# Two mask buffers for four, output staged by halves, expert weights expanded tile by tile

## The chip, the cores and the metric

The kernel runs on the 8 cores of one Trainium2 chip. Each core works alone on 2048 of the 16384 token rows and reads all weights itself; nothing is exchanged between cores. The metric is the device time of the slowest core in microseconds. Engines are named as in the profile: PE is TensorE (matmuls and transposes), DVE is VectorE, ACT is ScalarE, POOL is GpSimd, SP is SyncE. In this kernel POOL and SP compute nothing; they issue transfers. ACT issues some too.

## The reference

Two layers with a layernorm behind each. The first is a linear layer whose weight is kept or zeroed in blocks of 32 x 32, the second a linear layer with a mixture of eight rank-16 adapters, two of which are chosen for each token.

```python
# x: (16384, 4096); all of it float32
bm  = mask.reshape(128, 32, 128, 32).sum(axis=(1, 3)) > 0
w   = (weight.reshape(128, 32, 128, 32) * bm[:, None, :, None]).reshape(4096, 4096)
x   = layernorm(x + x @ w.T + bias)

probs = softmax(x @ Wr.T)                       # 8 experts
topk_p, topk_i = top_k(probs, 2)
wsel  = scatter(topk_p / sum(topk_p))           # (T, 8), two entries a row
h     = einsum('ti,eri->ter', x, A)             # rank 16
lora  = einsum('ter,te,eor->to', h, wsel, Bm) * 2.0
out   = layernorm(x + x @ Wb.T + bias2 + lora)
```

## The kernel before

**Tiling.** A core's 2048 rows are worked on in three chunks of 768, 768 and 512 rows (six, six and four tiles of 128). A chunk lies in SBUF twice: `xnat`, rows on partitions, and `x1t`, transposed, as the matmuls need it. For each chunk there are two calls of `layer_pass`, one for each layer. A pass runs over 16 column blocks `nci` of 256 output columns. For each block it needs the transposed weights of 256 x 4096 in one of the two buffers `wtb`, and then, for each tile, runs a bias matmul L475 and 32 matmuls L480 into a PSUM bank. VectorE adds the bank onto `xnat` (L500) and gathers layernorm statistics (L504).

**Weights.** In chunk 0 the weights are made: POOL loads 128 weight rows (`gen_subtile`, into one of two buffers `wstg`), in the first layer VectorE multiplies them by the expanded mask `q2full` (L412), TensorE transposes them (L433), ScalarE evicts them into `wtb` (L446). SP writes the finished block to the scratch tensor `wts`. Chunks 1 and 2 load the blocks from `wts` on SP's queue.

**The mask.** `maskpipe_a(ntt)` is for 128 mask rows, in two halves of 2048 columns. For each half POOL loads it into one of four buffers `mstg` (line 329 chooses it, line 334 waits until the reduction that last read it is done), and VectorE reduces 32 columns to one (L348). `maskpipe_b(ntt)` makes `q2full` from it with two small matmuls. Row groups 0 to 7 go through `maskpipe_a` before the first column block. After that block `nci` calls, behind its own matmuls and epilogues, `maskpipe_b` for two row groups and `maskpipe_a` for the groups 2 nci + 8 and 2 nci + 9 (lines 569 to 575), as long as there are any, so in blocks 0 to 11.

**What sets the order.** Each engine runs its instructions in the order in which the program emits them, and waits on semaphores. So POOL's queue in the first pass is, block after block: two weight loads (each waits for the transposes of the load before in its buffer), a bias load, four mask loads. VectorE's is: two multiplies, the epilogues of six tiles, the small steps of `maskpipe_b`, four reductions.

**Between the layers.** For each tile of the chunk: `ln_apply` scales the first half of the row on ScalarE and the second on VectorE, in place; `transpose_tile` makes `x1t` again (transposes L609, copies L620 on VectorE); `router_tile` computes the eight logits, picks two experts in nine small dependent steps on VectorE and writes the tile's weights, transposed, into 128 columns of `wselt` (L823). After the last tile L862 expands all of `wselt` from 8 to 128 partitions with a matmul against `e16b`, in pieces of at most 512 columns through the PSUM bank `pRE`, and L871 copies them to `wsele`. L883 computes the adapters' hidden values into `pH`, L895 multiplies them by `wsele`.

**Behind the second layer.** `ln_apply` with `write_out` scales a tile and writes it, in four quarters of 1024 columns. The even quarters go through ScalarE and `outstg[0]` and are written by ScalarE's own queue, the odd ones through VectorE and `outstg[1]` and SP's queue. Each quarter waits until the last write from its buffer has landed. If the next chunk has a tile with this number, POOL then loads it over the old one (`xnat<-xin`, it waits for both engines' last quarter), and `transpose_tile` transposes it. VectorE's quarters of the next tile stand behind these copies L620 in its queue. The first weight load of the next chunk stands on SP's queue behind all of its writes.

Of the kernel before, what the change touches and what calls it, by code (L numbers as in the profile page):

```python
# [39 lines left out]
def build_program(t_core, chunk_sizes):  # L40
# [33 lines left out]
    with contextlib.ExitStack() as st:  # L74
# [31 lines left out]
        def sdma(q, dst, src):  # L106
# [18 lines left out]
        bmft = sbuf("bmft", [128, KT * 128], BF16)  # L125
        wrt = sbuf("wrt", [128, KT * E], BF16)
        wstg = [sbuf("wstg0", [128, D], BF16), sbuf("wstg1", [128, D], BF16)]
        mstg = [sbuf(f"mstg{i}", [128, D // 2], BF16) for i in range(4)]
        bs2t = [sbuf(f"bs2t{i}", [128, 128], F32) for i in range(4)]
        bm4t = [sbuf("bm4t0", [4, 128], BF16), sbuf("bm4t1", [4, 128], BF16)]  # L130
        q2full = sbuf("q2full", [128, KT * 128], BF16)
        outstg = [sbuf("outstg0", [128, D // 4], F32),
                  sbuf("outstg1", [128, D // 4], F32)]
        g_t = sbuf("g_t", [128, maxchunk], BF16)
        wselt = sbuf("wselt", [E, maxchunk], BF16)
        wsele = sbuf("wsele", [128, maxchunk], BF16)
# [29 lines left out]
        def _(sc):  # L166
# [10 lines left out]
            "pt_free": [None, None],  # L177
            "pt_i": 0,
            "wstg_free": [None, None],
            "mstg_free": [0, 0, 0, 0],  # L180
            "maskpipe_free": [0, 0],
            "wtb_free": [None, None],
            "wtb_scrw": [None, None],
# [142 lines left out]
        def maskpipe_a(ntt):  # L326
            s4 = ntt % 4
            for hf in range(2):
                sl = (ntt * 2 + hf) % 4
                gres = [None]  # L330

                @block.gpsimd
                def _(g, ntt=ntt, hf=hf, sl=sl):
                    if state["mstg_free"][sl]:
                        g.wait_ge(sV.h, state["mstg_free"][sl])
                    gres[0] = gdma(
                        g, mstg[sl][:, :],
                        mask[ntt * 128:(ntt + 1) * 128,
                             hf * (D // 2):(hf + 1) * (D // 2)])
                gs, gv = gres[0]  # L340

                @block.vector
                def _(v, hf=hf, sl=sl, s4=s4, gs=gs, gv=gv,
                      bf2=(bs2_free[s4] if hf == 0 else None)):
                    v.wait_ge(gs.h, gv)
                    if bf2 is not None:
                        v.wait_ge(bf2[0].h, bf2[1])
                    sV.inc(v.tensor_reduce(  # L348
                        bs2t[s4][:, hf * 64:(hf + 1) * 64].unsqueeze(2),
                        mstg[sl][:, :].rearrange("p (kb j) -> p kb j", j=32),  # L350
                        AX, ALU.add))
                state["mstg_free"][sl] = sV.n
# [325 lines left out]
        def ln_apply(i, write_out=None, t0=0):  # L678
            pd = state["prep_done"][i]
            if write_out is not None:  # L680
                ofree = state.setdefault("outstg_free", [None, None])
                for qt in range(4):
                    k = qt % 2
                    ob = outstg[k]
                    of = ofree[k]
                    if qt % 2 == 0:
                        @block.scalar
                        def _(sc, i=i, pd=pd, qt=qt, ob=ob, of=of):
                            if qt == 0:
                                sc.wait_ge(sV.h, pd)  # L690
                            if of is not None:
                                sc.wait_ge(of[0].h, of[1])
                            sC.inc(sc.activation(  # L693
                                ob[:, :],
                                xnat[:, i * D + qt * 1024:
                                     i * D + (qt + 1) * 1024],
                                AF.Identity, bias=nmbt[:, i:i + 1],
                                scale=rstdt[:, i:i + 1]))
                            sc.wait_ge(sC.h, sC.n)
                            sdma(sc,  # L700
                                 write_out[t0 + i * 128:t0 + (i + 1) * 128,
                                           qt * 1024:(qt + 1) * 1024],
                                 ob[:, :])
                        ofree[k] = (sSs[(gidx2[0] - 1) % NS],
                                    sSs[(gidx2[0] - 1) % NS].n)
                    else:
                        @block.vector
                        def _(v, i=i, pd=pd, qt=qt, ob=ob, of=of):
                            if qt == 1:
                                v.wait_ge(sV.h, pd)  # L710
                            if of is not None:
                                v.wait_ge(of[0].h, of[1])
                            sV.inc(v.tensor_scalar(  # L713
                                ob[:, :],
                                xnat[:, i * D + qt * 1024:
                                     i * D + (qt + 1) * 1024],
                                rstdt[:, i:i + 1], nmbt[:, i:i + 1],
                                ALU.mult, ALU.add))
                        vv = sV.n
                        hres = [None]  # L720

                        @block.sync
                        def _(sy, i=i, qt=qt, ob=ob, vv=vv):
                            sy.wait_ge(sV.h, vv)
                            hres[0] = hdma(
                                sy,
                                write_out[t0 + i * 128:t0 + (i + 1) * 128,
                                          qt * 1024:(qt + 1) * 1024],
                                ob[:, :])
                        ofree[k] = hres[0]  # L730
                return [(sC, sC.n), (sV, sV.n)]
            else:
                @block.scalar
# [101 lines left out]
        for c, chunk in enumerate(chunk_sizes):  # L835
# [3 lines left out]
            layer_pass(0, c, nt, None)  # L839
            attn_done_v = sV.n  # L840

            for i in range(nt):
                apw = ln_apply(i)
                x2t_i = transpose_tile(i, apw)
                router_tile(i, i % 2, x2t_i)
            state["x1t_ready"] = sV.n
            wselt_done = sV.n

            hws = []
            off = 0  # L850
            while off < chunk:
                w_ = min(512, chunk - off)
                hws.append((off, w_))
                off += w_
            for off, w_ in hws:
                @block.tensor
                def _(t, off=off, w_=w_, wd=wselt_done,
                      pref=state["pre_free"]):
                    t.wait_ge(sV.h, wd)
                    if pref:  # L860
                        t.wait_ge(sV.h, pref)
                    sT.inc(t.matmul(pRE[:, 0:w_], e16b[0:E, :],  # L862
                                    wselt[0:E, off:off + w_],
                                    start=True, stop=True))
                state["wsel_free"] = sT.n
                tv = sT.n

                @block.vector
                def _(v, off=off, w_=w_, tv=tv):
                    v.wait_ge(sT.h, tv)  # L870
                    sV.inc(v.tensor_copy(wsele[:, off:off + w_],  # L871
                                         pRE[:, 0:w_]))
                state["pre_free"] = sV.n
            wsele_done = sV.n

            for off, w_ in hws:
                @block.tensor
                def _(t, off=off, w_=w_, phf=state["ph_free"]):
                    if phf:
                        t.wait_ge(sV.h, phf)  # L880
                    mm = None
# [15 lines left out]
                                           wsele[:, off:off + w_], ALU.mult))  # L897
                state["ph_free"] = sV.n
            g_done = sV.n
            state["x1t_ready"] = wselt_done  # L900

            layer_pass(1, c, nt, g_t, lora_gate=(sV, g_done))
            state["g_free"] = sT.n
# [67 lines left out]
```

## Time and profile before

| | us |
|---|---|
| median of 3 runs | 3230.58 |
| lowest, highest | 3226.74, 3311.98 |
| the profiled execution | 3226.74 |
| its span on the slowest core (core 3) | 3225.2 |
| spans of all cores | 3199.0 to 3225.2 |
| PE busy | 2407.2 (75%) |
| DVE busy | 933.3 (29%) |
| ACT busy | 336.5 (10%) |
| POOL busy | 107.5 (3%) |

All rows are from core 3 in one execution, with times in microseconds from the start of its span. Busy shares are means over stages that have different limits: in the first pass, to about 935 us, the weights are made, and PE is busy for less of the time than in the later ones. Landing times are from the issue of a transfer to its completion. A releaser after "<-" is what ended an engine's idle time.

### The profile page before, as it was taken

Reading aid. Unit: us, or ns where it says so; the run is one execution under the profiler, and the core shown is the slowest. Engines: PE = TensorE matmul, PEld = TensorE weight load, DVE = VectorE, ACT = ScalarE, POOL = GpSimd, SP = SyncE. Lnnn points to the kernel's source line nnn. Section 1 sums busy time; section 2 is a strip of 40 time slices with the busy share of each in tenths; the row PEclk is TensorE's granted clock in tenths of the full one; section 3 lists DMA queues with packets and bytes.
Section 4 is the critical chain, followed back from the end, with each engine's and each line's share of the span. In section 5 each row is a group of like instructions: output and inputs, shape, how many; then the busy total and the mean of one; then the engine's idle time right before and its main releaser. Section 6 shows DMA issues by size and latency. Waiting matters only on the chain.

```text
span 3225.2 us, 49429 instructions; the slowest of 8 cores (3199.0 to 3225.2 us)
## 1 busy us (share of the span) xinstructions
PE 2407.2 (75%) x21109; PEld 1948.3 (60%) x21109; DVE 933.3 (29%) x1653; ACT 336.5 (10%) x385; POOL 107.5 (3%) x190
## 2 busy tenths in 40 slices
PE   1275656657766888888429999779999349988994
PEld 1154544545654677676318888558888238866884
DVE  1735354453342111111212222432222212232222
ACT  0011110101121212212100000100000100000001
POOL 2100000000000000000000000000000000000000
PEclk6587878778877999999659999879999679988997
DMA  9875665755422564564463232203332454542553
GB/s 101 136 158 106 133 128 113 150 101 116 106 54 54 115 151 107 123 143 107 143 160 94 82 108 82 81 24 86 93 98 82 128 162 135 147 123 56 145 142 141
DMA packets 268865, 364.01 MB, mean 113 GB/s; under 512 B 39138, under 2 KB 174306, under 8 KB 258274
## 3 DMA queue, kind: packets, MB, share of 16 engines
q1 hardware_dynamic: 209210, 224.44, 24.0%
q0 software_dynamic: 54832, 119.63, 22.8%
q10 hardware_dynamic: 4608, 16.78, 1.3%
q8 instruction: 170, 2.79, 0.4%
q14 instruction: 45, 0.37, 0.0%
HBM read 377.69 MB, written 102.76 MB: 149 GB/s over the span
## 4 chain that ended last, share of the span: by engine, by line
PE 70%; DMA 9%; DVE 8%; ACT 7%; issue 5%; POOL 0%; DVEq 0%; ACTq 0%; SPq 0%; POOLq 0%
PE pmm L480 59%; ACT wtb L446 6%; DMA xnat<-xin 4%; PE pmm L475 3%; PE pT L609 3%; DVE bs2t L348 3%; DVE wstg L412 2%; DMA out<-outstg 2%; PE pT L433 2%; PE pH L883 1%; DMA wstg<-bm 1%; PE pmm L489 1%; DMA wtb<-wts 1%; DMA wstg<-w 1%; DMA mstg<-mask 1%
## 5 line engine op out<-in xcount | busy, mean ns | idle before, releaser
L480 PE MATMUL pmm<-wtb,x1t 128*128 128x256 bf16 x16384 | 1924.4, 277 | 0.0
L480 PEld LDWEIGHTS pmm<-wtb,x1t 128*128 128x128 bf16 x16384 | 1584.7, 99 | 260.0 <-issue 2.3
L500 DVE SCALAR_TENSOR_TENSOR xnat<-pmm,xnat 128x256 bf16<-128x256 f32 x512 | 217.6, 425 | 1754.5 <-PE pmm L489 895.6
L433 PE MATMUL pT<-ident,wstg 128*128 128x128 bf16 x2048 | 179.9, 246 | 260.5 <-DVE wstg L412 189.5
L446 ACT ACTIVATE wtb<-pT 128x1024 bf16<-128x1024 bf16 x256 | 247.7, 1021 | 1192.3 <-PE pT L433 1191.1
L433 PEld LDWEIGHTS pT<-ident,wstg 128*128 128x128 bf16 x2048 | 145.7, 111 | 293.6 <-issue 289.8
L609 PE MATMUL pT<-ident,xnat 128*128 128x128 bf16 x1024 | 117.2, 303 | 227.3 <-DMA xnat<-xin 190.7
L609 PEld LDWEIGHTS pT<-ident,xnat 128*128 128x128 bf16 x1024 | 99.8, 138 | 244.2 <-issue 241.9
L504 DVE BATCH_NORM_STATS2 bnbt<-xnat 128x6 f32<-128x256 bf16 x512 | 218.7, 427 | 53.5 <-DVE xnat L500 0.9
L475 PE MATMUL pmm<-wtb,ones 1*128 1x256 bf16 x512 | 142.8, 279 | 77.2 <-ACT wtb L446 50.2
L475 PEld LDWEIGHTS pmm<-wtb,ones 1*128 1x128 bf16 x512 | 46.4, 91 | 183.3 <-issue 183.3
L662 ACT ACTIVATE stdt<-vpe 128x1 f32<-128x1 f32 x32 | 6.5, 203 | 1417.5 <-DVE vpe L655 1417.5
L348 DVE TENSOR_REDUCE bs2t<-mstg 128x64 f32<-128x2048 bf16 x64 | 142.5, 2278 | 6.5 <-DMA mstg<-mask 6.5
L620 DVE COPY x1t<-pT 128x1024 bf16<-128x1024 bf16 x128 | 88.3, 692 | 191.6 <-PE pT L609 191.5
L412 DVE TENSOR_TENSOR wstg<-wstg,q2full 128x4096 bf16<-128x4096 bf16 x32 | 140.1, 4418 | 2.9 <-DMA wstg<-w 2.9
L489 PE MATMUL pmm<-bmft,g_t 128*128 128x256 bf16 x256 | 69.8, 273 | 0.0
L693 ACT ACTIVATE outstg<-xnat,nmbt,rstdt 128x1024 f32<-128x1024 bf16 x32 | 39.7, 1239 | 138.9 <-DMA out<-outstg 138.9
L381 PE MATMUL pWT<-bm4t,e4b 4*128 4x128 bf16 x32 | 7.1, 223 | 57.7 <-DVE bm4t L373 57.7
L94 POOL DMA_DIRECT2D mstg<-mask x64 | 34.0, 532 | 468.4 <-DVE bs2t L348 426.6
L94 POOL DMA_DIRECT2D xnat<-xin x16 | 8.5, 538 | 1119.4 <-ACT outstg L693 924.1
L713 DVE TENSOR_SCALAR outstg<-xnat,rstdt,nmbt 128x1024 f32<-128x1024 bf16 x32 | 25.9, 810 | 63.1 <-DMA out<-outstg 63.1
L816 PE MATMUL pWT<-ident,wselb 128*8 128x128 bf16 x16 | 4.2, 265 | 53.0 <-DVE wselb L806 53.0
(56 smaller groups left out, 361.5 us busy)
## 6 DMA issues: line engine op xcount, KB each, us to landing
wts<-wtb SPq DMA_DIRECT2D x32, 2112.0 KB, 16.1
mstg<-mask POOLq DMA_DIRECT2D x64, 512.0 KB, 8.0
wstg<-w POOLq DMA_DIRECT2D x32, 1024.0 KB, 10.1
wstg<-wb POOLq DMA_DIRECT2D x32, 1024.0 KB, 9.6
xnat<-xin POOLq DMA_DIRECT2D x16, 1024.0 KB, 11.5
out<-outstg SPq DMA_DIRECT2D x32, 512.0 KB, 2.8
out<-outstg ACTq DMA_DIRECT2D x32, 512.0 KB, 3.7
wstg<-am POOLq DMA_DIRECT2D x1, 1024.0 KB, 10.7
```

What stands on the lines that cost most here:

```text
L94: q.dma_start(dst, src).then_inc(s.h, 16)
L348: sV.inc(v.tensor_reduce(bs2t[s4][:, hf * 64:(hf + 1) * 64].unsqueeze(2), mstg[sl][:, :].rearrange("p (kb j) -> p kb j", j=32), AX, ALU.add))
L412: sV.inc(v.tensor_tensor(wstg[sl][:, :].rearrange("p (kb j) -> p kb j", j=32), wstg[sl][:, :].rearrange("p (kb j) -> p kb j", j=32), q2ful ...
L433: mm = t.transpose(pT[k][:, j * 128:(j + 1) * 128], wstg[sl2][:, kt * 128:(kt + 1) * 128], ident[:, :])
L446: sC.inc(sc.activation(wtb[slw][:, :].rearrange("p (kt n) -> p kt n", n=NCW) [:, gp * 8:(gp + 1) * 8, sub * 128:sub * 128 + 128], pT[kk][: ...
L475: t.matmul(pmm[bk][:, 0:NCW], ones1[0:1, :], wtb[sl][0:1, KT * NCW:KT * NCW + NCW], start=True, stop=False)
L480: mm = t.matmul(pmm[bk][:, 0:NCW], x1t[:, kt * maxchunk + i * 128: kt * maxchunk + (i + 1) * 128], wtb[sl][:, kt * NCW:(kt + 1) * NCW], st ...
L489: mm = t.matmul(pmm[bk][:, 0:NCW], lora[:, i * 128:(i + 1) * 128], bmft[:, nci * NCW:(nci + 1) * NCW], start=False, stop=True)
L500: sV.inc(v.scalar_tensor_tensor(sl_ap, pmm[bk][:, 0:NCW], 1.0, sl_ap, ALU.mult, ALU.add))
L504: sV.inc(v.bn_stats(bnbt[:, i * 96 + nci * 6:i * 96 + (nci + 1) * 6], sl_ap))
L609: mm = t.transpose(pT[k][:, j * 128:(j + 1) * 128], xnat[:, i * D + kt * 128:i * D + (kt + 1) * 128], ident[:, :])
L620: sV.inc(v.tensor_copy(x1t[:, :].rearrange("p (kt t) -> p kt t", t=maxchunk) [:, gp * 8:(gp + 1) * 8, i * 128:(i + 1) * 128], pT[kk][:, :] ...
```

## The change

It has three parts.

1. `mstg` has two buffers in place of four. A mask half uses buffer `(ntt * 2 + hf) % 2`, so that each half has one buffer of its own, and its load waits for the reduction of the same half of the row group before.
2. `outstg` has two buffers of 2048 columns in place of 1024 (the memory is that of the two mask buffers). A tile is scaled and written in two halves, one by ScalarE, one by VectorE and SP, with one write each.
3. The expansion of `wselt` to `wsele` is done tile by tile: a matmul of 128 columns behind each `router_tile`, into a quarter of `pH` in place of `pRE`, and one copy for each four tiles or the rest. The hidden matmuls L883 now wait for the last of these copies, since they write the same bank.

```diff
-        mstg = [sbuf(f"mstg{i}", [128, D // 2], BF16) for i in range(4)]
+        mstg = [sbuf(f"mstg{i}", [128, D // 2], BF16) for i in range(2)]
-        outstg = [sbuf("outstg0", [128, D // 4], F32),
-                  sbuf("outstg1", [128, D // 4], F32)]
+        outstg = [sbuf("outstg0", [128, D // 2], F32),
+                  sbuf("outstg1", [128, D // 2], F32)]
-            "mstg_free": [0, 0, 0, 0],
+            "mstg_free": [0, 0],
-                sl = (ntt * 2 + hf) % 4
+                sl = (ntt * 2 + hf) % 2
@@ ln_apply, with write_out
-                for qt in range(4):
-                    k = qt % 2
...
+                @block.scalar
+                def _(sc, i=i, pd=pd, of=of0):
+                    sc.wait_ge(sV.h, pd)
+                    if of is not None:
+                        sc.wait_ge(of[0].h, of[1])
+                    sC.inc(sc.activation(
+                        outstg[0][:, :],
+                        xnat[:, i * D:i * D + 2048],
+                        AF.Identity, bias=nmbt[:, i:i + 1],
+                        scale=rstdt[:, i:i + 1]))
+                    sc.wait_ge(sC.h, sC.n)
+                    sdma(sc,
+                         write_out[t0 + i * 128:t0 + (i + 1) * 128, 0:2048],
+                         outstg[0][:, :])
...
+                @block.vector
+                def _(v, i=i, pd=pd, of=of1):
...
+                    sV.inc(v.tensor_scalar(
+                        outstg[1][:, :],
+                        xnat[:, i * D + 2048:i * D + 4096],
...
+                @block.sync
+                def _(sy, i=i, vv=vv):
+                    sy.wait_ge(sV.h, vv)
+                    hres[0] = hdma(
+                        sy,
+                        write_out[t0 + i * 128:t0 + (i + 1) * 128, 2048:4096],
+                        outstg[1][:, :])
@@ between the layers, behind router_tile
+                @block.tensor
+                def _(t, i=i, wt_v=wt_v, ph_evac=ph_evac):
+                    t.wait_ge(sV.h, wt_v)
+                    if ph_evac:
+                        t.wait_ge(sV.h, ph_evac)
+                    sT.inc(t.matmul(
+                        pH[:, (i % 4) * 128:(i % 4 + 1) * 128],
+                        e16b[0:E, :],
+                        wselt[0:E, i * 128:(i + 1) * 128],
+                        start=True, stop=True))
+                tv = sT.n
+                if i % 4 == 3 or i == nt - 1:
+                    g0 = (i // 4) * 4
+                    @block.vector
+                    def _(v, i=i, g0=g0, tv=tv):
+                        v.wait_ge(sT.h, tv)
+                        sV.inc(v.tensor_copy(
+                            wsele[:, g0 * 128:(i + 1) * 128],
+                            pH[:, 0:(i + 1 - g0) * 128]))
...
-                    sT.inc(t.matmul(pRE[:, 0:w_], e16b[0:E, :],
-                                    wselt[0:E, off:off + w_],
-                                    start=True, stop=True))
...
-                    sV.inc(v.tensor_copy(wsele[:, off:off + w_],
-                                         pRE[:, 0:w_]))
```

## Rows read from the trace of the kernel before

**Rows 1.** The page's chain that ended last, its shares by line.

```profile
PE pmm L480 59%; ACT wtb L446 6%; DMA xnat<-xin 4%; PE pmm L475 3%; PE pT L609 3%; DVE bs2t L348 3%; DVE wstg L412 2%; DMA out<-outstg 2%; PE pT L433 2%; PE pH L883 1%; DMA wstg<-bm 1%; PE pmm L489 1%; DMA wtb<-wts 1%; DMA wstg<-w 1%; DMA mstg<-mask 1%
```

**Rows 2.** The same chain in time (start, us, what): first and last reductions.

```profile
203.43 6.66 DVE bs2t L348 x3
...
764.63 6.66 DVE bs2t L348 x3
```

**Rows 3.** Timeline (start, us, engine, line, operation, idle before) of one block.

```profile
454.34 8.86 DVE L348 TENSOR_REDUCE bs2t<-mstg 128x64 f32<-128x2048 bf16 x4
457.22 0.55 POOL L94 DMA_DIRECT2D mstg<-mask  x1 [30.85 <-DVE bs2t L348]
459.40 0.53 POOL L94 DMA_DIRECT2D mstg<-mask  x1 [1.64 <-DVE bs2t L348]
...
463.11 8.75 DVE L412 TENSOR_TENSOR wstg<-wstg,q2full 128x4096 bf16<-128x4096 bf16 x2
...
472.27 0.53 POOL L94 DMA_DIRECT2D wstg<-w  x1 [7.95 <-PE pT L433]
...
477.65 5.33 PE L480 MATMUL pmm<-wtb,x1t 128*128 128x256 bf16 x32
...
483.13 3.67 PE L480 MATMUL pmm<-wtb,x1t 128*128 128x256 bf16 x32
```

**Rows 4.** Landings: masks issued at 204.12, 457.22, 459.40; w issued at 472.27.

```profile
DMA to landing us min/median/max: 5.4/5.4/5.4
...
DMA to landing us min/median/max: 7.0/7.0/7.0
...
DMA to landing us min/median/max: 7.1/7.1/7.1
...
DMA to landing us min/median/max: 8.5/8.5/8.5
```

**Rows 5.** Timeline of the start: reductions, multiplies and loads.

```profile
115.77 2.29 DVE L348 TENSOR_REDUCE bs2t<-mstg 128x64 f32<-128x2048 bf16 x1 [1.00 <-DMA mstg<-mask]
...
140.18 0.53 POOL L94 DMA_DIRECT2D mstg<-mask  x1 [2.15 <-PE pWT L381]
...
140.74 1.08 POOL L94 DMA_DIRECT2D wstg<-w  x2
...
150.29 2.29 DVE L348 TENSOR_REDUCE bs2t<-mstg 128x64 f32<-128x2048 bf16 x1 [0.73 <-DMA mstg<-mask]
...
156.67 4.43 DVE L412 TENSOR_TENSOR wstg<-wstg,q2full 128x4096 bf16<-128x4096 bf16 x1 [1.18 <-DMA wstg<-w]
...
162.83 4.43 DVE L412 TENSOR_TENSOR wstg<-wstg,q2full 128x4096 bf16<-128x4096 bf16 x1 [1.73 <-DMA wstg<-w]
```

**Rows 6.** Windows: stretch, engines' busy time, clock, DMA share, GB/s.

```profile
140.00:157.00 17.00, 2.71 (x10) 0.64 (x9) 11.28 (x12) 0.00 (x0) 3.70 (x7) 0.50 1.04 167
```

**Rows 7.** The chain in time at the first chunk boundary.

```profile
1559.86 1.24 ACT outstg L693
...
1567.45 12.23 DMA xnat<-xin
...
1584.46 0.81 DVE outstg L713
1585.39 2.82 DMA out<-outstg
...
1589.72 11.62 DMA xnat<-xin
...
1654.05 10.51 DMA xnat<-xin
```

**Rows 8.** Timeline between the layers: ScalarE's apply of 2048 columns.

```profile
956.99 2.08 ACT L736 ACTIVATE xnat<-xnat,nmbt,rstdt 128x2048 bf16<-128x2048 bf16 x1
```

**Rows 9.** The chain at the second boundary, and windows of the tail.

```profile
2612.97 2.65 DMA out<-outstg
...
3188.00:3222.00 34.00, 0.00 (x0) 0.00 (x0) 6.27 (x8) 9.34 (x8) 0.00 (x0) 0.50 0.62 247
```

**Rows 10.** Timeline behind the last router tile of chunk 0.

```profile
1003.51 0.58 PE L862 MATMUL pRE<-wselt,e16b 8*128 8x512 bf16 x1 [0.57 <-DVE wselt L823]
...
1005.04 0.36 PE L862 MATMUL pRE<-wselt,e16b 8*128 8x256 bf16 x1 [0.94 <-DVE wsele L871]
```

More of the change, by code:

```diff
@@ L681, in ln_apply @@
                 ofree = state.setdefault("outstg_free", [None, None])
-                for qt in range(4):
-                    k = qt % 2
[L684 to L730, printed above, removed]
@@ new lines, in ln_apply @@
+                of0, of1 = ofree[0], ofree[1]
+                @block.scalar
[12 more added lines that the diff above has]
+                         outstg[0][:, :])
@@ new lines, in ln_apply @@
+                ofree[0] = (sSs[(gidx2[0] - 1) % NS],
+                            sSs[(gidx2[0] - 1) % NS].n)
+                @block.vector
+                def _(v, i=i, pd=pd, of=of1):
+                    v.wait_ge(sV.h, pd)
+                    if of is not None:
+                        v.wait_ge(of[0].h, of[1])
+                    sV.inc(v.tensor_scalar(
+                        outstg[1][:, :],
+                        xnat[:, i * D + 2048:i * D + 4096],
+                        rstdt[:, i:i + 1], nmbt[:, i:i + 1],
+                        ALU.mult, ALU.add))
@@ L731, in ln_apply @@
+                vv = sV.n
+                hres = [None]
+                @block.sync
[5 more added lines that the diff above has]
+                        outstg[1][:, :])
+                ofree[1] = hres[0]
                 return [(sC, sC.n), (sV, sV.n)]
@@ L840, in build_program @@
             attn_done_v = sV.n
+            ph_evac = state["ph_free"]
             for i in range(nt):
@@ L845, in build_program @@
                 router_tile(i, i % 2, x2t_i)
+                wt_v = sV.n
+                @block.tensor
[17 more added lines that the diff above has]
+                            pH[:, 0:(i + 1 - g0) * 128]))
+                    ph_evac = sV.n
             state["x1t_ready"] = sV.n
-            wselt_done = sV.n
+            wsele_done = sV.n
             hws = []
@@ L856, in _ @@
                 @block.tensor
-                def _(t, off=off, w_=w_, wd=wselt_done,
-                      pref=state["pre_free"]):
+                def _(t, off=off, w_=w_, phf=state["ph_free"],
+                      wd=wsele_done):
                     t.wait_ge(sV.h, wd)
-                    if pref:
-                        t.wait_ge(sV.h, pref)
-                    sT.inc(t.matmul(pRE[:, 0:w_], e16b[0:E, :],
-                                    wselt[0:E, off:off + w_],
-                                    start=True, stop=True))
[L865 to L870, printed above, removed]
-                    sV.inc(v.tensor_copy(wsele[:, off:off + w_],
-                                         pRE[:, 0:w_]))
[L873 to L878, printed above, removed]
                     if phf:
@@ L899, in build_program @@
             g_done = sV.n
-            state["x1t_ready"] = wselt_done
+            state["x1t_ready"] = wsele_done
             layer_pass(1, c, nt, g_t, lora_gate=(sV, g_done))
```

## The prediction, made before the changed kernel ran

> **What bounds the kernel now.** I began with the page's chain that ended last, to see on what the end of the span depends. It is TensorE work for the greater part, but the reader is to see three small shares in it that the change touches: the mask reductions L348 with 3%, the landings of out<-outstg with 2%, and xnat<-xin with 4% [rows 1]. Then I took the same chain in order of time, to see where L348 stands. It stands there 12 times, once for each of the first 12 column blocks of chunk 0's first pass, always on the chain [rows 2]. Then I read the timeline of one such block, to see what stands around it. Four reductions run back to back without a wait, both multiplies L412 follow without a wait, and then come the transposes, so that the matmuls start 23.3 us after the first reduction (477.65 - 454.34) [rows 3]. So in this pass VectorE's reductions, multiplies and the transposes are served one after the other, and TensorE idles. What keeps this stretch so short is that all its data is there: the next masks are issued while the four reductions run, and the next block's w at 472.27, some 40 us before its multiply. Last I read landing times and the chain at the chunk boundaries [rows 4 to 9].
>
> The sum is made against the profiled execution: 3226.7 us, a span of 3225.2. The median of the runs is 3230.6, 4 us more, which changes nothing below. A difference of about 2%, 65 us, is what a measurement of this kernel can tell from none.
>
> **Two mask buffers for four, in a block.** Mask halves go into buffers by number, one half each. With four buffers all four halves of a batch (two row groups, call them a and b, halves 1 and 2) are prefetched. With two, a1 and a2 are prefetched, b1 may be issued only after the reduction of a1, b2 after a2. POOL's queue is in order, and behind b2 stand both w loads of the next block, its bias load and the following masks. So w, which had 40 us of slack, is now issued in the middle of the critical stretch. This is the heart of the change in time. Work it out from the first reduction as zero:
> - a1 and a2 are reduced by 2.2 and 4.4. POOL issues 0.67 us after a reduction ends (457.22 is 2.88 after 454.34), so b1 at 2.9 and b2 at 5.1 [rows 3].
> - A mask issued there lands 7.0 and 7.1 us later [rows 4]. b1 lands at 9.9 and b2 at 12.2, and the reductions run 10.0 to 12.2 and 12.3 to 14.5.
> - Both w loads are issued right behind b2, at 5.6 and 6.2. The trace has this very burst once, at the start: a mask issued at 140.18, two w loads at 140.74. They land in order, each 6.2 us after the one before (a reduction at 150.29, then multiplies at 156.67 and 162.83, the first waits on w) [rows 5], with the DMA engines at a share of 1.04 [rows 6]. So the first w lands at 12.2 + 6.2 = 18.4 and the second at 24.7.
> - Multiplies of 4.4 us run 18.5 to 22.9 and 24.8 to 29.2. Today the second one ends at 17.5 (463.11 + 8.75 - 454.34). The rest (transposes, evictions, matmuls) moves as it is. So a block is longer by 11.7 us, and 12 blocks by 140 us.
>
> Bounds: if a mask lands in 5.4 us, as one did at 204 [rows 4], and w never makes a multiply wait after the first (a w alone lands in 8.5 us), the reductions end at 12.8, the multiplies run 14.5 to 23.3, and a block costs 5.8 us, 70 us in all. If both w loads share the engines and land together at 24.7, the multiplies end at 33.6 and a block costs 16.1, 193 us in all. I take the middle value, since the burst in the trace is exactly that case. The bias load lands at about 25, before the matmuls at 35, and costs nothing. If it came late it would cost at most its lateness.
>
> **Two mask buffers, at the start.** Sixteen halves are reduced before the first block. Today they are limited by the engines: from the 5th at 115.77 to the 16th at 150.29, 3.1 us each [rows 5]. With two buffers a pair takes 0.67 + 7.0 + 0.1 + 2.3 = 10.0 us, and refills begin with the 3rd half, which starts at the same 115.8 or so. The 16th starts six pairs and one half later, at 178, and w, queued behind the last mask, moves with it: +28 us. With 5.4 for 7.0 it is +18. I take 28. Both parts together: +168, between +88 and +221. Nothing hides either: TensorE has nothing else to do in both places.
>
> **Output in halves for quarters.** At a boundary the chain of a tile runs through apply, wait for the buffer's write, apply, then xnat<-xin, behind which the transposes stand, and VectorE's next apply is behind their copies.
> - First tile: from 1559.86 to the xin issue at 1567.45 are 7.6 us [rows 7]. After: one apply of 2048 on ScalarE, about 2.3 us (2 x 1.24 less a fixed part; the bf16 form of 2048 takes 2.08 [rows 8]), and 0.6 to the issue. This saves 4.7.
> - Other tiles: 1584.46 to 1589.72 are 5.3 us. After: one apply of 1.6 (2 x 0.81) and 0.6. This saves 3.0. The first boundary saves 4.7 + 5 x 3.0 = 19.7, the second 4.7 + 3 x 3.0. Its last two tiles load nothing: four applies and three waits of 2.9 become two of 1.6 and one wait of about 4.2 (2.9 and 1.3 for the other 512 KB), which saves 4.4. Together 18.1.
> - Against it: more is being written while xin loads. A load of the same size lands in 8.5 us alone [rows 4] and in 10.51 with one 512 KB write just ahead of it, in 11.62 with more of them around it [rows 7]. The write ahead is now 1 MB, and ScalarE's is 1 MB as well. I take 1.8 us on each of ten loads, 18 us, between 0.5 and 3.5. The next pass's first weight load, behind the last write on SP, loses 1.3 at each boundary, 2.6.
> - The tail: 8 MB are written in 34 us, with the engines at a share of 0.62 [rows 9], so 2 MB take 5.3 us of them. Today a quarter on ScalarE costs 1.24 + 2.7 + 0.2, eight times. After, four rounds of 2.3 + 0.2 and a write, which takes 4.0 (2.65 [rows 9] and 1.3 more) if it is alone and 6.7 if both halves are in flight. I take 5.1, so 30.4 for 34: -4, between -8 and +2.
>
> Together -21, between -45 and +5. One rule of the Trainium skill bears on the third point. The trace shows the slowed load with its writes around it, 11.62 for 8.5 [rows 4, 7]. "DMA: Bandwidth & Descriptors", section "Queues, rings and completion order", says that each DMA engine serves the queues with work in turn, packet by packet; by that rule writes of SP and ScalarE delay POOL's load wherever they overlap, larger writes all the more, and the trace agrees.
>
> **The expert weights, a tile at a time.** Each tile adds one small matmul. It lies under VectorE's next apply, for TensorE would wait for that anyway. The copy of 512 columns (0.69) with its wait moves from under the big pH matmuls onto VectorE's chain at tile 3: +1.2. At the end a matmul of 512, a copy and one of 256 (1003.51 to 1005.33, as the pH matmuls start behind the one at 1005.04 [rows 10]) shrink to a small matmul and a copy of 256: -0.7. In the chunk of four tiles the copy of 512 is the last: +0.6. In all +1.6, and within 0 to 4.
>
> **Sum.** 168 - 21 + 1.6 = +148.6, and 3226.7 + 148.6 = 3375 us, 4.5% above the median.
>
> **Rivals.**
> - The w loads share the engines instead of landing in order (16.1 a block): 28 + 193 - 21 + 1.6 = +202, 3429 us. Against it speaks the burst at the start, which landed in order. Chance 0.07.
> - The longer idle stretch lowers TensorE's granted clock for more of what follows. The first matmul group after the gap takes 5.33 us where later ones take 3.67 [rows 3], so the clock is already low at that point. A second slow group and slow transposes would cost 3 us a block: +36 on top, 3411 us. Since today's gap of 14 us already ends in a slow group, I give it 0.08.
> - The other side, not slower: refills are so quick that the stretch hardly grows. The place is b1's landing. If a mask of 512 KB landed like a write of 512 KB, in 2.65 us [rows 9], and w in the 4.2 taken above for 1 MB, the reductions would end at 10.2 and the multiplies at 19.1: 1.6 us a block, 19 in all, nothing at the start, and with -21 and +1.6 the time is 3226. It decides from the point at which blocks and start together cost under 85 us (65 + 21 - 1.6), about 5 us a block. For it speaks only that no other load runs in this stretch. Against it speak landings of 5.4 to 7.1 [rows 4]. The same page of the Trainium skill, section "Anatomy of one DMA — SWDGE (gpsimd) path", fits a POOL-issued load as 2.0 us plus its bytes over 436 GB/s, which gives 3.2 for a mask and 4.4 for w; by it the sum would be an estimated 5 us above the profiled execution, and the trace does not agree. Chance 0.08.
> - Faster: the same, and the writes cost the xin loads nothing, so that the boundaries give their full 40 us. Even then the time is about 3190, 1.3% less; over 2% needs a gain that no row holds. Chance 0.03.
>
> **Chances and range.** Forecast 0.74 (3310 to 3425, from the bounds of the blocks and boundaries), the two slower rivals 0.15, not slower 0.08, faster 0.03. Faster by over 2% is 0.02, within 2% 0.09, slower by over 2% 0.89. The range leaves out the not-slower cases and the far ends of both bounds: 3310 to 3430.
>
> **What the profile after would show.** If right: in the first pass reductions come in twos, the third and fourth waiting some 5 us for a mask; both w issues follow the fourth mask issue at once; L412 waits on w; a block takes 63 us instead of 51; the first matmuls start near 200 us; blocks 13 to 16 are unchanged. At the boundaries no wait between applies of a tile, and xin landings of 12 to 14 us. The prediction is wrong if L412 follows the reductions without a wait, or if masks in this stretch land in 4 us.

## The result, and the profile after

The changed kernel takes 3344.0 us, the median of 10 runs, for 3230.6 before. It is slower by a factor of 1.034 (95% interval 1.031 to 1.037). Executions in which a die had a lower granted clock and took over 1% longer, three of these ten, are in the medians but not in this factor. The profiled execution took 3341.8 us with a span of 3340.3 on core 3, 115.1 us more than before on the same core. The forecast was 3375, in a range of 3310 to 3430.

The page's chain that ended last, by line, shows which work took over (it answers to [rows 1]):

```profile
PE pmm L480 57%; DMA wstg<-w 7%; ACT wtb L446 5%; DMA xnat<-xin 4%; PE pmm L475 3%; PE pT L609 3%; DVE wstg L412 2%; PE pT L433 1%; PE pH L880 1%; DVE bs2t L348 1%; DMA mstg<-mask 1%; DMA wstg<-bm 1%; DMA wtb<-wts 1%; PE pmm L489 1%; DMA out<-outstg 1%
```

The load of w was 1% of the chain and is 7% of a longer one. The reductions fell from 3% to 1%: they are as long as before, but in a block the chain now runs through the landing of w and passes most of them by. Two groups of the page (busy time, mean ns, idle time before them and its releaser) say it per engine. VectorE idles 99 us for masks, the start included, and 58.6 us for w:

```profile
L348 DVE TENSOR_REDUCE bs2t<-mstg 128x64 f32<-128x2048 bf16 x64 | 145.0, 2282 | 100.1 <-DMA mstg<-mask 99.0
L412 DVE TENSOR_TENSOR wstg<-wstg,q2full 128x4096 bf16<-128x4096 bf16 x32 | 141.3, 4423 | 58.6 <-DMA wstg<-w 58.6
```

The timeline of one block's end and the next one's start, core 3, answers to [rows 3]. Here it is the fifth block's end, there the sixth's:

```profile
472.47 4.47 DVE L348 TENSOR_REDUCE bs2t<-mstg 128x64 f32<-128x2048 bf16 x2
475.35 0.53 POOL L94 DMA_DIRECT2D mstg<-mask  x1 [49.26 <-DVE bs2t L348]
477.84 0.53 POOL L94 DMA_DIRECT2D mstg<-mask  x1 [1.97 <-DVE bs2t L348]
478.39 1.08 POOL L94 DMA_DIRECT2D wstg<-w  x2
...
482.28 2.29 DVE L348 TENSOR_REDUCE bs2t<-mstg 128x64 f32<-128x2048 bf16 x1 [5.34 <-DMA mstg<-mask]
...
485.88 2.29 DVE L348 TENSOR_REDUCE bs2t<-mstg 128x64 f32<-128x2048 bf16 x1 [1.32 <-DMA mstg<-mask]
...
492.16 4.43 DVE L412 TENSOR_TENSOR wstg<-wstg,q2full 128x4096 bf16<-128x4096 bf16 x1 [3.99 <-DMA wstg<-w]
...
497.06 4.43 DVE L412 TENSOR_TENSOR wstg<-wstg,q2full 128x4096 bf16<-128x4096 bf16 x1 [0.47 <-DMA wstg<-w]
...
507.73 3.67 PE L480 MATMUL pmm<-wtb,x1t 128*128 128x256 bf16 x32
```

Count from the first reduction. The masks are issued at 2.9 and 5.4, the third reduction starts at 9.8 and the fourth at 13.4. Both w loads are issued at 5.9, behind the second mask, and the multiplies start at 19.7 and 24.6, each after a wait. The second ends at 29.0 for 17.5 before, and the matmuls start at 35.3 for 23.3. The long idle time of POOL, 49 us, is the other half of the story: its queue stands at a mask load all through the block's matmuls, with w behind it.

This block is typical of core 3, and core 3 is the dearest core. In the mean over twelve blocks and eight cores, the fourth reduction starts at 12.2 (6.6 before), the first multiply at 17.4 (8.8), the second ends at 27.1 (17.5), and the matmuls start at 32.9 (23.3). From the end of the second multiply to the matmuls it is 5.8 us in both kernels, so all of the loss lies in the waits ahead of the multiplies.

At the first chunk boundary the chain in time answers to [rows 7]:

```profile
1711.04 2.09 ACT outstg L689
...
1713.79 12.66 DMA xnat<-xin
...
1731.23 1.35 DVE outstg L706
...
1733.16 12.32 DMA xnat<-xin
...
1771.40 9.50 DMA xnat<-xin
```

One apply of 1.35 us and 0.6 to the issue stand where an apply, a write of 2.8, another apply and 0.5 stood. The loads themselves hardly got longer here: five on the chain are 58.3 us together for 56.5. At the second boundary they did, four are 50.4 for 43.6.

The tail answers to [rows 9], the chain in time again:

```profile
3312.82 5.99 DMA out<-outstg
...
3321.12 3.92 DMA out<-outstg
...
3327.35 3.92 DMA out<-outstg
```

Only the first write of 1 MB takes 6 us, with both halves started at once. After that the two engines' writes lie one behind the other, and each takes 3.9 us, for 2.7 for half as much.

Where the 115.1 us of core 3 are, from the starts of the same instructions in both traces, and beside it the median of each stretch over all eight cores, after less before:

| stretch | core 3 | all cores |
|---|---|---|
| until the first reduction | -6.1 | |
| first reduction to first matmuls | +21.3 | +20.5 |
| the 12 blocks with masks | +135.6 | +113.6 |
| boundary 1 | -18.7 | -13.8 |
| boundary 2 | -11.2 | -12.8 |
| tail | -8.0 | -8.3 |
| all else | +2.2 | |

The block row is 105 to 136 us on the single cores. The first row is chance: it lies ahead of anything the change touches, and over the traces of this study the first reduction on core 3 starts anywhere between 98.9 and 107.4 us.

### The profile page after: what moved, and what is told of

It reads as the page before. It is cut to its first block, busy times and chain, and to the rows that moved or that the text cites. A ratio compares the mean times of both kernels' runs of the same rounds, so it can differ in the third digit from the quotient of the medians.

```text
span 3340.3 us, 49316 instructions; the slowest of 8 cores (3286.9 to 3340.3 us)
## 1 busy us (share of the span) xinstructions
PE 2420.0 (72%) x21120; PEld 1958.8 (59%) x21120; DVE 933.4 (28%) x1637; ACT 331.1 (10%) x369; POOL 107.5 (3%) x190
## 4 chain that ended last, share of the span: by engine, by line
PE 67%; DMA 15%; DVE 6%; issue 6%; ACT 5%; POOL 0%; DVEq 0%; ACTq 0%; SPq 0%; POOLq 0%
PE pmm L480 57%; DMA wstg<-w 7%; ACT wtb L446 5%; DMA xnat<-xin 4%; PE pmm L475 3%; PE pT L609 3%; DVE wstg L412 2%; PE pT L433 1%; PE pH L880 1%; DVE bs2t L348 1%; DMA mstg<-mask 1%; DMA wstg<-bm 1%; DMA wtb<-wts 1%; PE pmm L489 1%; DMA out<-outstg 1%
## 5 line engine op out<-in xcount | busy, mean ns | idle before, releaser
L433 PE MATMUL pT<-ident,wstg 128*128 128x128 bf16 x2048 | 189.9, 257 | 385.2 <-DVE wstg L412 324.8
L433 PEld LDWEIGHTS pT<-ident,wstg 128*128 128x128 bf16 x2048 | 155.6, 116 | 418.0 <-issue 413.5
L475 PE MATMUL pmm<-wtb,ones 1*128 1x256 bf16 x512 | 143.1, 279 | 75.0 <-ACT wtb L446 50.4
L412 DVE TENSOR_TENSOR wstg<-wstg,q2full 128x4096 bf16<-128x4096 bf16 x32 | 141.3, 4423 | 58.6 <-DMA wstg<-w 58.6
L689 ACT ACTIVATE outstg<-xnat,nmbt,rstdt 128x2048 f32<-128x2048 bf16 x16 | 33.5, 2096 | 80.8 <-DMA out<-outstg 80.8
## 6 DMA issues: line engine op xcount, KB each, us to landing
xnat<-xin POOLq DMA_DIRECT2D x16, 1024.0 KB, 12.8
```

What stands on the lines that cost most here:

```text
L412: sV.inc(v.tensor_tensor(wstg[sl][:, :].rearrange("p (kb j) -> p kb j", j=32), wstg[sl][:, :].rearrange("p (kb j) -> p kb j", j=32), q2ful ...
L433: mm = t.transpose(pT[k][:, j * 128:(j + 1) * 128], wstg[sl2][:, kt * 128:(kt + 1) * 128], ident[:, :])
L475: t.matmul(pmm[bk][:, 0:NCW], ones1[0:1, :], wtb[sl][0:1, KT * NCW:KT * NCW + NCW], start=True, stop=False)
```

## The experiments

The theory: the loss is all in the first pass, from the two mask buffers, and it has two parts that overlap. VectorE waits for masks that may be loaded only behind its own reductions, and both w loads stand behind the last of these masks on POOL's queue. The rival: the wait for the masks is the whole of it. A second question was what the other two parts of the change give by themselves, and a third why the boundaries gained more than the forecast had. A ratio below is the time of a kernel over that of the kernel before, measured beside it; above 1 is slower.

### Two mask buffers alone

The kernel before with this edit only:

```diff
-        mstg = [sbuf(f"mstg{i}", [128, D // 2], BF16) for i in range(4)]
+        mstg = [sbuf(f"mstg{i}", [128, D // 2], BF16) for i in range(2)]
-                sl = (ntt * 2 + hf) % 4
+                sl = (ntt * 2 + hf) % 2
```

> The kernel before with the first part of the change alone: two mask buffers. Theory: the two mask buffers hold the whole loss, because POOL's queue carries both w loads of the next block behind the last mask of the batch. Against the kernel before, the changed kernel's trace has +15 us until the first matmuls and +11.3 us in each of 12 blocks, so this kernel should take 151 us more than before, 3377 us, a ratio of 1.047. Rival: the three parts are not additive and the other two hold part of the loss; then this kernel is at or under the changed kernel's 1.034.

Measured: a ratio of 1.058 (1.049 to 1.066). That is above both. The trace shows why this run proves little: in passes that are the same in both kernels, three pairs of cores took 33 to 55 us longer, each pair in another pass. On core 3 it is the second pass of chunk 0. The windows (stretch, busy times, granted clock, DMA share, GB/s) of that pass on core 3, first in this run and then in the changed kernel:

```profile
1176.00:1756.00 580.00, 520.63 (x4190) 402.99 (x4190) 83.93 (x200) 118.10 (x129) 22.42 (x43) 0.82 0.51 114
```

```profile
1179.60:1704.50 524.90, 462.38 (x4191) 374.50 (x4191) 83.94 (x200) 117.61 (x128) 22.04 (x42) 0.96 0.56 126
```

The granted clock is 0.82 for 0.96, and the same matmuls take 580 us for 525. So the kernel was run again, on another chip.

> The kernel of e1_two_masks once more, in more rounds. Its trace had, on some pairs of cores, stretches some 45 to 55 us longer in passes that are the same in both kernels, and its ratio of 1.058 was above the 1.047 of the sum. If that was chance, the ratio comes back to 1.04 to 1.05: +21 at the start and 9.5 to 11.3 us in each of 12 blocks, +135 to +157 us. If two mask buffers alone do cost more than in the changed kernel, it stays near 1.058.

Measured: 1.043 (1.039 to 1.047), and no stretched pass in the trace. On the median core the start is 21.9 us longer and the 12 blocks 119.0 us. The first value was disturbed: its trace shows it, and in its two untraced executions the slowest core had a mean clock of 0.828 and 0.820, for about 0.84 here. What lowered the clock stays open. The second value fits the sum. The loss is additive and it is all in this part.

### The other two parts alone

The changed kernel with four mask buffers. SBUF has no room for both, so that the third and fourth lie in `outstg`, which is first used after the last mask:

```diff
+        mstg += [outstg[k][:, :].bitcast(BF16)[:, 0:D // 2] for k in range(2)]
-                sl = (ntt * 2 + hf) % 2
+                sl = (ntt * 2 + hf) % 4
```

> The changed kernel with its first part undone: four mask buffers, the third and fourth in the memory of outstg, which is not in use in the first pass. Theory: the first pass is again that of before, and what is left is what the staging by halves and the tile-wise expansion give: boundaries -19 and -11, tail -8, expansion +2, in all -36 us, 3193 us, a ratio of 0.989. Rival (the prediction's sizes for this part): -21 + 1.6, a ratio of 0.994.

Measured: 0.989 (0.986 to 0.993), as the traces' stretches said; the prediction's own 0.994 is outside. The 12 blocks take 615.5 us on the median core, for 615.2 before. So the change is a gain of 34 us and a loss of some 140, and with the room found elsewhere it is the gain alone.

The kernel before with the third part alone, the tile-wise expansion:

```diff
+                    sT.inc(t.matmul(
+                        pH[:, (i % 4) * 128:(i % 4 + 1) * 128],
+                        e16b[0:E, :],
+                        wselt[0:E, i * 128:(i + 1) * 128],
...
-                    sT.inc(t.matmul(pRE[:, 0:w_], e16b[0:E, :],
```

> The kernel before with the third part of the change alone: the expert weights expanded tile by tile. The trace of the changed kernel has +0.6 us in chunk 0 from the first matmuls of block 13 to the hidden matmuls, and the prediction put +1.6 for three chunks. Theory: +1 to +2 us, a ratio of 1.000 to 1.001. Rival: taking out a matmul and a copy ahead of the hidden matmuls shortens the chain, -2 us, 0.999. Either is within what can be measured; the place to look is the trace between the layers.

Measured: 0.9996 (0.998 to 1.001). Nothing can be told, as expected. The stretch from block 13 to the second pass is 242.6 us on the median core for 242.3, less apart than two cores of one run.

### What makes the price of a block

Three buffers in turn, with the kernel before:

```diff
-                sl = (ntt * 2 + hf) % 4
+                sl = (ntt * 2 + hf) % 3
```

> The kernel before with three mask buffers, used in turn. Now only the last half of a batch must wait for a reduction, the first of the batch, so it is issued 2.9 us after the first reduction starts, and both w loads right behind it. Queue theory (w behind the last mask sets the price): the mask lands at 9.9, w at 16 and 22, the second multiply ends at 26.8 for 17.5, +9 us a block, +112 with little at the start, a ratio of 1.035. Rival (the reductions' wait for the mask sets the price): the last reduction runs 10.0 to 12.3 for 6.6 to 8.9, +3.4 us a block, +41, a ratio of 1.013.

Measured: 1.030 (1.019 to 1.041). The interval holds the queue theory's 1.035 and not the rival's 1.013. The 12 blocks are 81.5 us longer on the median core, 6.8 a block, less than the queue theory's 9 and twice the rival's 3.4. The timeline of core 3:

```profile
490.50 6.66 DVE L348 TENSOR_REDUCE bs2t<-mstg 128x64 f32<-128x2048 bf16 x3
493.38 0.53 POOL L94 DMA_DIRECT2D mstg<-mask  x1 [48.61 <-DVE bs2t L348]
493.93 1.08 POOL L94 DMA_DIRECT2D wstg<-w  x2
...
498.95 2.29 DVE L348 TENSOR_REDUCE bs2t<-mstg 128x64 f32<-128x2048 bf16 x1 [1.78 <-DMA mstg<-mask]
...
504.29 4.42 DVE L412 TENSOR_TENSOR wstg<-wstg,q2full 128x4096 bf16<-128x4096 bf16 x1 [3.06 <-DMA wstg<-w]
...
510.27 4.42 DVE L412 TENSOR_TENSOR wstg<-wstg,q2full 128x4096 bf16<-128x4096 bf16 x1 [1.55 <-DMA wstg<-w]
```

The mask costs 1.8 us here, w another 4.6. The step that was too dear in my working is the landing: the single mask, issued alone, landed within 5.6 us for 7.0, and w 5.3 us behind it for 6.2. So a third buffer removes only a part of the loss, because one mask load behind a reduction is enough to hold w back.

Two buffers, but w ahead of the blocked masks on POOL's queue:

```diff
-                        for ntt in (nci * 2 + 8, nci * 2 + 9):
-                            if ntt < KT:
-                                maskpipe_a(ntt)
+                        if nci * 2 + 8 < KT:
+                            maskpipe_a(nci * 2 + 8)
+                            gen_load(L, nci * 2 + 2)
+                            gen_load(L, nci * 2 + 3)
+                            maskpipe_a(nci * 2 + 9)
```

> The kernel with two mask buffers of e1_two_masks, but with both w loads of the next block put ahead of the batch's last two mask loads on POOL's queue. The masks wait as before. Queue theory: w has landed long before, the reductions end at 14.6 and both multiplies follow without a wait, the second ends at 23.4 for 17.5: +5.9 us a block, with +15 to +20 at the start +89, a ratio of 1.028. Rival (the wait for the masks alone sets the price): no change against e1_two_masks, 1.047.

Measured: 1.029 (1.021 to 1.037), the queue theory's 1.028 and far from 1.047. The blocks are 66.7 us longer, 5.6 each for the expected 5.9. The timeline of core 3 (L420 is the multiply here):

```profile
501.68 4.47 DVE L348 TENSOR_REDUCE bs2t<-mstg 128x64 f32<-128x2048 bf16 x2
...
510.54 2.29 DVE L348 TENSOR_REDUCE bs2t<-mstg 128x64 f32<-128x2048 bf16 x1 [4.39 <-DMA mstg<-mask]
...
513.55 2.29 DVE L348 TENSOR_REDUCE bs2t<-mstg 128x64 f32<-128x2048 bf16 x1 [0.73 <-DMA mstg<-mask]
...
515.76 8.75 DVE L420 TENSOR_TENSOR wstg<-wstg,q2full 128x4096 bf16<-128x4096 bf16 x2
```

The waits for masks are still there, the waits for w are gone. The reverse, four mask buffers and a late w:

```diff
+                late = red_ready[min(ntt // 2 * 2 + 6, KT - 1)]
+                if L == 0 and 2 <= ntt < 26:
+                    g.wait_ge(sV.h, late)
```

> The kernel before, all four mask buffers, with one wait more: both w loads of blocks 2 to 13 are issued only when the batch's second mask half is reduced, as they are in the changed kernel by the order of POOL's queue. No reduction waits for a mask. It prices the late w alone. From the first reduction as zero: w is issued at 5.1 and 5.7, lands at 13.6 and 19.8, the second multiply ends at 24.3 for 17.5: +6.8 us a block, +82, a ratio of 1.025. With e4_w_ahead (the masks' wait alone, +5.6 us a block in its trace) it tells how the 9.5 us that a block lost on the median core are made: if both delays lay one behind the other the sum would be over 12, so they overlap in part. Rival (w's lateness costs nothing beside the masks' wait): under +3 us a block.

Measured: 1.025 (1.021 to 1.029), the expected value. The blocks are 78.9 us longer, 6.6 each for 6.8. In the timeline (L415 is the multiply) four reductions run without a wait, and the loads issued at 498.35 keep the first multiply waiting 4.7 us:

```profile
493.28 8.85 DVE L348 TENSOR_REDUCE bs2t<-mstg 128x64 f32<-128x2048 bf16 x4
498.35 1.14 POOL L94 DMA_DIRECT2D wstg<-w  x2 [48.04 <-DVE bs2t L348]
...
506.80 4.43 DVE L415 TENSOR_TENSOR wstg<-wstg,q2full 128x4096 bf16<-128x4096 bf16 x1 [4.67 <-DMA wstg<-w]
...
511.64 4.42 DVE L415 TENSOR_TENSOR wstg<-wstg,q2full 128x4096 bf16<-128x4096 bf16 x1 [0.41 <-DMA wstg<-w]
```

So the masks' wait alone costs 5.6 us a block, the late w alone 6.6, and both together 9.5 (9.9 with two buffers alone). They overlap: while VectorE waits for a mask, w is on its way, and the engines are busy with both. Curing one of the two gives back a third to two fifths.

### What slows the loads at a boundary

The changed kernel without ScalarE's writes at the two chunk boundaries, so that half of the output of chunks 0 and 1 is missing. It ran once, for its trace:

```diff
-                    sdma(sc,
+                    if t0 == t0s[-1]:
+                        sdma(sc,
```

> The changed kernel without ScalarE's writes at the two chunk boundaries: the first half of the output columns of chunks 0 and 1 is computed but not written. It shows what slows the loads xnat<-xin. Theory (loads share the engines with whatever is written meanwhile): at the first boundary the first three loads, 12.7, 12.3 and 12.5 us, go down to about 11, and the boundary is shorter by some 5 us. Rival (only SP's write, issued just ahead of the load, counts): all of them stay at 11 to 12.5.

Measured, in the chain in time of core 3 at the first boundary:

```profile
1705.65 9.98 DMA xnat<-xin
...
1722.35 9.68 DMA xnat<-xin
...
1738.73 9.73 DMA xnat<-xin
```

They are 9.7 to 10.0 us, for 12.3 to 12.7 with the writes, and the boundary is 8.0 us shorter on this core. Sharing is right, and on this core its price is larger than expected. The price differs by core: on core 1 the first three loads went from 13.0, 12.6 and 12.5 to 11.9, 11.7 and 11.5. Over the eight cores the first boundary is 5.8 us shorter by the medians, for the 5 expected, and the nine loads on the chain take 10.6 us in the mean, for 12.4 with ScalarE's writes and 10.7 in the kernel before. What SP's write alone costs a load is then, on core 3, an estimated 1.2 to 1.5 us over the 8.5 of a w load issued elsewhere [rows 4]; by the same difference it is up to 4.3 on other cores.

### A better order

If the loss is one of order, it should go with the reductions put where VectorE has time, between the epilogues of tiles 1 to 4, and the two buffers kept:

```diff
                 state["bank_free"][bk] = sV.n - 1
+                if L == 0 and 1 <= i <= 4 and wt_ready is not None:
+                    ntt = nci * 2 + 8 + (i - 1) // 2
+                    if state["making"] and ntt < KT:
+                        maskpipe_a(ntt, ((i - 1) % 2,))
```

> The changed kernel, two mask buffers and all, with the four reductions of a batch placed on VectorE's queue between the epilogues of tiles 1 to 4 for behind the last one. If the loss is one of order, a late issue of masks and w behind the reductions, it goes away though there are still two buffers: masks and w land while TensorE runs the block's matmuls, and the 8.9 us of reductions leave the chain as well. Per block 42.4 us for 51.3, -107 for 12 blocks, +15 to +20 at the start, -36 for the rest: 3100 us, a ratio of 0.96. Rival: a reduction of 2.28 us and an epilogue of 0.95 together crowd the 3.8 us that a tile's matmuls take, or the last mask still comes too late; then the gain is under half of that.

Measured: 0.969 (0.964 to 0.974). The direction and most of the size are right, and the value is 0.009 short. The timeline of core 3:

```profile
423.02 2.27 DVE L348 TENSOR_REDUCE bs2t<-mstg 128x64 f32<-128x2048 bf16 x1
...
430.25 1.08 POOL L94 DMA_DIRECT2D wstg<-w  x2
...
431.27 2.29 DVE L348 TENSOR_REDUCE bs2t<-mstg 128x64 f32<-128x2048 bf16 x1 [0.55 <-DMA mstg<-mask]
...
436.25 2.29 DVE L348 TENSOR_REDUCE bs2t<-mstg 128x64 f32<-128x2048 bf16 x1 [1.71 <-DMA mstg<-mask]
...
442.14 4.42 DVE L412 TENSOR_TENSOR wstg<-wstg,q2full 128x4096 bf16<-128x4096 bf16 x1
447.43 4.43 DVE L412 TENSOR_TENSOR wstg<-wstg,q2full 128x4096 bf16<-128x4096 bf16 x1 [0.86 <-DMA wstg<-w]
```

w is now issued 12 us ahead of its multiply, which no longer waits; the second waits 0.9. A block takes 44.4 us on the median core for 51.3 before and the 42.4 expected. The same with four buffers:

> The same order of the reductions with four mask buffers, two of them in the memory of outstg. If two buffers are enough once the order is right, it differs from e7_reductions_between only by the start, 15 to 20 us: 3083 us, a ratio of 0.955. Rival: the second pair of buffers is still needed in the blocks, and this one is faster by more than 60 us.

Measured: 0.958 (0.953 to 0.964), and 3099 us in the profiled execution, the fastest kernel here. Its blocks take 42.9 us, so that the second pair of buffers gives 1.5 us a block and 19 at the start, 37 in all. That is more than the 17 expected and less than the rival's 60: with the right order two buffers are nearly, not quite, enough.

## Why the prediction was right, and where its terms were off

**The bound and the chain.** That reductions, multiplies and transposes are served one after the other held. In the block shown every step came within 1.2 us of its forecast: third reduction 9.8 for 10.0, fourth 13.4 for 12.3, multiplies 19.7 and 24.6 for 18.5 and 24.8, second end 29.0 for 29.2, matmuls at 35.3 for 35. The head of POOL's queue was the right thing to look at, and the two experiments that move w alone show it.

**A block's price** was put at 11.7 and is 11.3 on core 3, 9.5 on the median core, within the bounds of 5.8 and 16.1. Core 3 is the dearest of the eight cores, which go from 8.8 up, so that the close figure there is partly luck. The term mis-sized is the landing of w, 6.2 us behind the load ahead of it, taken from the burst at the start. In the mean over blocks and cores the fourth reduction starts at 12.2, as forecast, and then each w lands 5.2 us behind the load ahead of it (5.9 and 5.2 on core 3). These two steps are the 2.1 us by which the second multiply ends ahead of its forecast, 27.1 for 29.2. Why core 3's loads are slower than others' no run here tells. The rest did move "as it is". One slip in the lower bound: by its own terms w lands at 5.6 + 8.5 = 14.1 and not 14.5, so the bound is 5.4 and not 5.8.

**The start** was put at +28 and is +21. The term mis-sized there is the mask's landing, 7.0, taken from a stretch with four masks in flight. With two in flight the chain in time at the start shows it falling, and the bound of +18, from 5.4, was nearer:

```profile
104.85 7.11 DMA mstg<-mask
114.93 6.21 DMA mstg<-mask
...
149.32 5.24 DMA mstg<-mask
```

**The output by halves** was put at -21 and is -37.9 on core 3 (-34.9 by the medians of the stretches), the largest miss, inside its bounds of -45 and +5. Three terms were off on core 3. First the growth of the loads xnat<-xin: 1.8 on each of ten was 8.6 us in all on the nine that are on the chain. In the mean over the eight cores these nine grew by 15 us, 1.7 each, so the size was right for the chip and too large for the core that ended last. The tenth, of the last tile of boundary 1, never was: the chain goes from the last apply to SP's first weight load. I had counted it in. Second, the applies: 1.34 us on VectorE for 1.6, and 2.10 on ScalarE for 2.3, a double apply is less than two. From the landing of one load to the issue of the next it is 6.7 us for 10.1, which saves 3.4 a tile for the 3.0 put. Third, the tail: after the first round the writes take 3.9 us, for the 5.1 taken, and it gave 8 us for 4. The mechanism of sharing was right, as the run without ScalarE's writes shows.

**The expansion** was put at +1.6 and can't be told from zero.

**The sum.** 3375 less 3342, 33 us: 7 from the start, 6 from chance ahead of the first reduction, 4 from the blocks, 17 from the output, and 1 back from the rest. The start and the blocks were put too dear and the output's gain too small, so none of these misses made up for another.

**The rivals.** w in order, not shared: the first multiply could start 4.9 us before the second, so the first is out. A lower clock for more of what follows: the transposes are slower, L433 takes 257 ns in the mean for 246, but they and the evictions still end 5.8 us behind the second multiply. The first matmul group takes 5.3 us to the start of the next in the mean over cores and blocks, for 5.2 before, and the four groups behind it run at full speed in both. So the 3 us a block did not come. "Not slower" needed masks in 3 us; the quickest of the changed kernel's 512 mask loads landed in 5.1.

**The signs.** Reductions in twos, both w issues right behind the fourth mask, L412 waiting on w, a block of 62.4 us on core 3 for the 63 put, and unchanged blocks 13 to 16 (242.9 us for 242.6) all came. The fourth reduction waits 1.3 us and not some 5, since its mask landed some 3.6 us behind the third's and the third reduction fills 2.3 of them. The first matmuls start at 188.6 for "near 200". Of the nine loads of xin on the chain four took 12 to 14 us, one 14.1 and four 9.5 to 12.0.

## What to carry to other kernels

A queue that issues loads in order makes them all wait for the one at its head. Before taking away prefetch buffers, write down what stands behind the first load that must then wait, and when it was issued until now: here the dear part was not only the mask but a weight load with 40 us of slack that lost all of it. The buffers could be had here from memory that another stage owns, and an order in which the consumer runs early, in another engine's shadow, was worth more than the buffers: 0.969 with two against 0.989 with four in the old order.

## What the runs showed of the hardware

Loads issued on one queue landed in order also under load, w 4.8 to 7.2 us behind w in the changed kernel's blocks. A write of 1 MB took 3.9 us for 2.7 for 512 KB. The first loads of 1 MB at the first boundary took 12.3 to 12.7 us on core 3 with two writes of 1 MB around them and about 9.8 with one; on the other cores 11.4 to 15.6 and 9.3 to 12.8.

TensorE's granted clock behind its idle time can be read for two blocks. The windows of the block shown before, from the first transposes to the second matmul group, on core 3:

```profile
467.00:471.00 4.00, 2.76 (x24) 2.41 (x25) 4.00 (x2) 1.94 (x2) 0.00 (x0) 0.50 1.01 180
472.00:477.00 5.00, 2.43 (x32) 1.85 (x32) 0.00 (x0) 5.00 (x6) 1.04 (x2) 1.00 0.76 118
477.70:482.90 5.20, 5.20 (x33) 3.86 (x32) 0.00 (x0) 0.00 (x0) 0.00 (x0) 0.67 0.97 177
```

and of the block shown of the changed kernel:

```profile
496.80:501.00 4.20, 3.67 (x32) 3.17 (x32) 3.94 (x1) 2.58 (x3) 0.00 (x0) 0.50 1.03 208
501.70:507.00 5.30, 3.73 (x32) 3.18 (x32) 0.00 (x0) 4.31 (x5) 0.00 (x0) 0.62 0.02 3
507.80:511.40 3.60, 3.60 (x33) 3.04 (x33) 0.00 (x0) 0.00 (x0) 0.00 (x0) 1.00 0.88 249
```

Behind 13.8 us of idle time the first transposes ran at 0.50 (1.2 GHz), the next at 1.00 (2.4 GHz), and then most of the first matmul group ran low again, 0.67 in the mean. Behind 24.7 us the transposes stayed at 0.50 to 0.62 and the group ran at 1.00. In this pair the block with the longer gap had the faster group, but a pair shows no rule: over twelve blocks and eight cores the first group ran at full speed 38 times of 96 before and 22 times of 96 in the changed kernel. What decides it these rows don't tell.

A pass of 525 us took 580 us on cores 2 and 3 of one run, with a granted clock of 0.82 for 0.96 and the same instructions, while cores 0, 1, 6 and 7 took 525. In the same execution the last pass took 294 us for 247 on cores 0 and 1, at 0.82 for 1.00.
